# Attention and feed-forward on eight cores: the last five softmax turns move to DMA, and a weight load is cut into eight

**Trace summary.** How to read it: one execution, slowest core, us unless ns; L and a number is a source line. 1 busy time by engine, 2 the same in 40 slices (tenths; PEclk the granted TensorE clock), 3 DMA queues, 4 the chain that set the end, 5 groups by cost and what they waited for, 6 DMA issues and landing times.

```text
span 1419.6 us, 19556 instructions; the slowest of 8 cores (1415.8 to 1419.6 us)
## 1 busy us (share of the span) xinstructions
PE 1375.0 (97%) x6756; PEld 647.2 (46%) x6888; DVE 669.1 (47%) x1174; ACT 363.3 (26%) x633; POOL 43.1 (3%) x59
## 2 busy tenths in 40 slices
PE   7799999999999999999999999999999999999996
PEld 4344444444444454444444444444444444444443
DVE  2265565555553473363363264254265255246245
ACT  3243333333332243203103203202202302301300
POOL 1010010000010010000000000000000000000000
PEclk9899999999999999999999999999999999999999
DMA  9999989988666267041032032032023023012102
GB/s 172 191 190 173 152 145 155 131 171 142 147 120 140 53 208 237 1 127 52 1 104 74 1 105 75 1 104 75 1 79 100 1 67 106 7 37 76 36 21 84
DMA packets 100512, 137.06 MB, mean 97 GB/s; under 512 B 58176, under 2 KB 64448, under 8 KB 99392
## 3 DMA queue, kind: packets, MB, share of 16 engines
q1 hardware_dynamic: 79056, 89.65, 23.5%
q0 software_dynamic: 21360, 46.14, 19.1%
HBM read 113.89 MB, written 46.14 MB: 113 GB/s over the span
## 4 chain that ended last, share of the span: by engine, by line
PE 89%; DMA 6%; DVE 2%; issue 1%; POOL 0%; ACT 0%; DVEq 0%; SPq 0%; ACTq 0%; POOLq 0%
PE pD L305 31%; PE pS L417 15%; PE pO L417 15%; PE pD L285 11%; PE pD L296 7%; PE pD L314 7%; DMA wq<-w_qkv 3%; DMA pwT<-pw 2%; PE pO L360 1%; PE pS L335 1%; DMA xs<-x 0%; DVE pS L580 0%; DVE cc L582 0%; POOL wq L824 0%; PE pT L346 0%
## 5 line engine op out<-in xcount | busy, mean ns | idle before, releaser
L640 DVE TENSOR_TENSOR hsb<-hrl 128x512 bf16<-128x512 bf16 x256 | 108.1, 425 | 292.0 <-ACT hrl L440 291.9
L440 ACT ACTIVATE hrl<-pD 128x512 bf16<-128x512 f32 x256 | 153.0, 598 | 351.1 <-PE pD L305 344.3
L285 PE MATMUL pD<-xnT,wq 128*128 128x512 bf16 x993 | 224.2, 379 | 5.4 <-DMA wq<-w_qkv 3.2
L305 PE MATMUL pD<-xnc,fcA 128*128 128x512 bf16 x1006 | 222.7, 379 | 0.9
L305 PE MATMUL pD<-xnc,fcB 128*128 128x512 bf16 x1004 | 221.3, 379 | 1.1
L305 PEld LDWEIGHTS pD<-xnc,fcB 128*128 128x128 bf16 x1024 | 100.4, 98 | 120.7
L305 PEld LDWEIGHTS pD<-xnc,fcA 128*128 128x128 bf16 x1024 | 99.8, 98 | 119.8
L285 PEld LDWEIGHTS pD<-xnT,wq 128*128 128x128 bf16 x1024 | 97.6, 98 | 111.8 <-issue 4.4
L296 PE MATMUL pD<-wq,xnT 128*128 128x512 bf16 x512 | 121.2, 386 | 9.4 <-DMA wq<-w_qkv 6.1
L522 ACT ACTIVATE gsb<-acc 128x1024 bf16<-128x1024 bf16 x32 | 33.8, 1056 | 336.6 <-DVE acc L694 336.6
L314 PE MATMUL pD<-wo,oT 128*128 128x512 bf16 x506 | 114.6, 379 | 1.7 <-ACT oT L476 1.3
(11 more groups left out here) (64 smaller groups left out, 801.2 us busy)
## 6 DMA issues: line engine op xcount, KB each, us to landing
xi<-x SPq DMA_DIRECT2D x32, 512.0 KB, 5.2
out<-xi SPq DMA_DIRECT2D x32, 512.0 KB, 3.2
xt<-x SPq DMA_DIRECT2D x24, 512.0 KB, 7.2
xn_sc<-xnT POOLq DMA_DIRECT2D x8, 1024.0 KB, 8.0
st_sc<-stt SPq DMA_DIRECT2D x32, 256.0 KB, 3.8
wpr_sc<-w_projT POOLq DMA_DIRECT2D x16, 512.0 KB, 8.2
xnc<-xn_sc SPq DMA_DIRECT2D x8, 1024.0 KB, 9.0
sti<-st_sc SPq DMA_DIRECT2D x32, 256.0 KB, 5.4
```

Of the source, the lines that this page charges most:

```text
L285: mm = E.matmul(bank[:], A["wq"][:, base: base + 128], xnT[:, kc, c0: c0 + 512], start=(kc == 0), stop=(kc == 7))
L305: mm = E.matmul(bank[:], A["fcA" if part < 16 else "fcB"][:, w0: w0 + 128], A["xnc"][:, x0: x0 + 512], start=(kc == 0), stop=(kc == 7))
L440: E.activation(dst, pD[n % 3][:], AF.Relu if kind == "fc" else AF.Copy).then_inc(a_d, 1)
L640: E.tensor_tensor(A["hsb"][:, c0: c0 + 512], hr, hr, ALU.mult).then_inc(v_h, 1)
```

**Starting point.**

| | before |
|---|---|
| time, median of 3 runs | 1420.4 us (1420.31 to 1420.56) |
| time of the profiled execution, its span | 1421.12 us, 1419.6 us |
| spans of the 8 cores | 1415.8 to 1419.6 us |
| TensorE busy | 1375.0 us, 97% of the span |
| VectorE, ScalarE, GpSimd busy | 47%, 26%, 3% |
| granted TensorE clock, mean of each core | 0.993 to 0.996 |
| chain that ended last | PE 89%, DMA 6%, DVE 2%, issue 1% |

**Task.**

```python
xn = layernorm(x)
# attention in windows of 4 rows, stride 2, 8 heads of 128
qkv = xn @ w_qkv
win = qkv[:, idx]                      # idx: starts 0, 2, 4, ...; 4 rows each
q, k, v = split(win)
attn = softmax(einsum('bnqhd,bnkhd->bnhqk', q, k) * C ** -0.5)
y = einsum('bnhqk,bnkhd->bnqhd', attn, v) @ w_out + b_out
s = zeros.at[:, idx].add(y)
# feed-forward
h = square(relu(xn @ W_fc.T)); y = h @ W_proj.T
for _ in range(5): mem = 0.9 * mem + y - (mem > 1); spikes += mem > 1
out = x + s * silu(spikes / 5)
```

**Patch.** Steps 28 to 32 leave `ON_PE`, so their weights are turned by the DMA transpose of the SyncE queue (`turn_weights` there); TensorE's transposes and ScalarE's copies for them fall away, and `attend` and `spread` wait for the DMA instead. The load of `fcB` was four transfers of 1 MB, all issued when the last v was done; now it is eight of 512 KB, two after the first product of each of steps 29 to 32. The loads of the projection weights stand behind it in GpSimd's order, unchanged.

```diff
 FILL = {28: 2, 29: 3, 30: 3, 31: 3, 32: 3}
-ON_PE = (0, 1, 28, 29, 30, 31, 32)
+ON_PE = (0, 1)
 EARLY = range(29, NA)
...
                     if kc == 0 and w == 0 and part in (0, 16):
-                        E.wait_ge(d_fa, 128) if part == 0 else E.wait_ge(d_fb, 64)
+                        E.wait_ge(d_fa if part == 0 else d_fb, 128)
...
         E.wait_ge(p_d, done_with(("v", NA - 1, 1)))
         E.wait_ge(d_cf, 16 * 8)
-        for b in range(4):
-            E.dma_start(fcB[:, 2 * b: 2 * b + 2, :], fc_sc[:, 2 * b: 2 * b + 2, :]).then_inc(d_fb, 16)
+        for b in range(8):
+            if b % 2 == 0:
+                step_begins(29 + b // 2)
+            k0, c0 = 2 * (b // 2), 1024 * (b % 2)
+            E.dma_start(fcB[:, k0: k0 + 2, c0: c0 + 1024], fc_sc[:, k0: k0 + 2, c0: c0 + 1024]).then_inc(d_fb, 16)
         E.wait_ge(d_cp, 16 * 16)
```

**Estimate beforehand.** TensorE was taken to bound steps 28 to 32, its chain of waits almost without a gap. 1420.4 us less 2.2 for the removed turns plus 2.2 for the last transfer's wait gave 1420.4 us, range 1418.1 to 1424.8.

**After the run.** The edit cost 1.0% of the run time.

The changed kernel takes 1434.5 us (median of 4 runs, 1433.7 to 1438.0) against 1420.5 us: ratio 1.0102, interval 1.0089 to 1.0115, so 14 us slower. The profiled execution took 1434.8 us. Executions with a low clock on one die are left out of all times and ratios, and as both of the run that holds back only the largest load were of that kind, its undisturbed cores 4 to 7 alone are read.

What follows compares the result with a forecast made beforehand.

Steps and rivals of the forecast that it cites:

- the size of the last landing: Step 32: its weights' DMA transfer lands an estimated 10.3 us after issue, against 8.1 us available; a wait of about 2.2 us.
- the rival load: Step 32: projection weights, about 7 MB, queue from the same moment behind the last megabyte, with DMA engines already full.
- the loss: Step 32: TensorE waits about 2.2 us for the last transfer, all of it paid at the end.
- the gain: Steps 28 to 32: five turns of eight transposes leave TensorE, 5 x 0.45 = 2.2 us.
- The strongest contrary case: Step 32: transfer slows like the stores, lands after 15 us, waits 6.9 us; 1425.1 us. Slower by over 0.2%: 0.21.
- steps 28 to 31 would be in time: Steps 28 to 31: product with V comes 8 to 9 us after the weights are written; no wait expected.

**Why the prediction was wrong.**

It forecast no change, 1420.4 us: 2.2 us gained on TensorE by leaving out five turns (the transposes of a step's softmax weights), and 2.2 us lost because the last turn, now a DMA transfer, would land 10.3 us after its issue, 2.2 us after TensorE needs it.

**The main cause.** The changed kernel takes 14 us more because the DMA turn of step 32, the last of the attention, stands beside nearly 8 MB of weight loads and lands after 20.5 us, where it has 7.9 us; TensorE waits 12.9 us for it. With the projection weights (6.8 MB) held until that turn had landed, the wait was gone, and the stretch from the product of step 27 to the first use of the second half of the feed-forward weights went from 68.7 to 71.3 us down to 55.1 us, on all eight cores (56.74 us before the change). With step 32's turn alone put back on TensorE it was 55.5 us.

**The step that failed: the size of the last landing.** The place, the direction and the rival load were named rightly; 10.3 us was not: it was 20.5. The prediction gives no working for 10.3. The value lies inside the landings of the same transfers early in the kernel, 4.4 to 12.2 us (their middle is 8.3), and it is the one that makes the loss equal to the gain. There the DMA engines were just as full by their busy share (1.13 from 105 to 125 us, 1.01 from 535 to 545). But a busy share does not tell how much work stands beside a transfer. From 112 to 115 us the two kinds of queue in the kernel before moved (packets, MB, share; q1 is SyncE's, with the turns, q0 GpSimd's, with the loads):

```profile
q1 hardware_dynamic: 566, 0.14, 74.8%
q0 software_dynamic: 125, 0.24, 58.4%
```

There the loads come 512 KB at a time, so the turns met 125 packets of the loads for 566 small ones; in step 32 after the change the two alternated, 330 to 332 in 4 us. The Trainium skill ("DMA: Bandwidth & Descriptors", section "Queues, rings and completion order") has engines switch between queues packet by packet, and the trace agrees. With about 4 MB beside the turn instead of nearly 8 it landed after 13.9 to 15.8 us; behind the last 1 MB of the feed-forward weights only, after 5.0 to 5.5 us; alone it took 3.1 us. The strongest contrary case that the prediction named, a landing of 15 us and 1425.1 us, came nearer, but it too was scaled from landings beside other loads, and it lay outside the stated range (up to 1424.8).

The 20.5 us have two parts: some 5 us in which the turn had been issued and moved nothing, and 15 us in which its 1,054 packets passed. The first could be read before the change. A turn issued at 244.90 us there landed after 11.4 us, with 1.5 MB from GpSimd issued some 4 us before it; from 244 to 247 and from 247 to 250 only GpSimd's queue moved packets, and SyncE's moved its first after 251.

```profile
244.90 1.26 SPq L769 DMA_TRANSPOSE pwT<-pw  x1
...
q0 software_dynamic: 158, 0.46, 97.8%
...
q0 software_dynamic: 120, 0.25, 99.6%
```

For the second, the pace of a load stood there too: from 500 to 504 us it moved 321 packets, 80 per us, so a thousand packets that each let one of the load's pass need about 13 us.

```profile
q0 software_dynamic: 321, 1.25, 103.5%
```

With the 6 us before the first packet that is some 19 us, an estimate made afterwards, against 18.9 to 21.2 measured. That the two queues alternate one for one was shown only after the change.

**A term that was left out: the clock.** After 12 us of idling TensorE's granted clock was at 0.50, and the product and the output projection behind the wait took 7.3 us instead of 4.2. That is 3.0 us on top of the wait, all of it on the path that set the end. Wait and clock are 15.9 us; the stretch of the slowest core grew by 14.4, as some 1.5 us of the gain were still there.

**The gain was right in kind and too large.** Five turns were counted at 0.45 us, 2.2 us. Where nothing was late, the stretch became 1.65 us shorter; four turns without the last returned 1.2 us, 0.3 each. In steps 29 to 32 the two feed-forward products at the start of the step took 3.8 us instead of 3.62, some 0.7 us in all, where 0.6 are missing: TensorE now arrives earlier, and the second product seems to wait for the PSUM bank (one of three that these products share in turn) that VectorE frees with the first of two bias additions. Step 31 before and after the change (start, us, instruction):

```profile
524.04 3.62 PE L305 MATMUL pD<-xnc,fcA 128*128 128x512 bf16 x16
524.71 1.28 DVE L633 SCALAR_TENSOR_TENSOR stt<-bo,pD 128x512 bf16<-128x512 f32 x2
...
522.16 3.82 PE L305 MATMUL pD<-xnc,fcA 128*128 128x512 bf16 x16
523.26 1.28 DVE L633 SCALAR_TENSOR_TENSOR stt<-bo,pD 128x512 bf16<-128x512 f32 x2
```

The first addition, 0.68 us long, ends 1.35 us after the products begin before the change and 1.78 us after it; the second product is due after half of 3.62, 1.81 us. This last point is read from the traces alone; no run took that wait away. And a gain of 1.65 us, 0.12% of the time, lies inside the intervals of whole-kernel times (0.9980 to 1.0002 in the run that shows it), so only the stretch shows it.

**What the split of the load did.** Alone it changed nothing (ratio 0.9998, 0.9988 to 1.0008). Beside the DMA turns it matters: without it the turn of step 28 falls into the old burst of loads, landing after 20.4 us and stopping TensorE for 13.1 us, and the kernel takes some 22 us more than before instead of 14. The prediction's reading that steps 28 to 31 would be in time was right, thanks to it: their turns landed after 3.1 to 6.9 us. The price is that the loads now all stand at step 32: its turn waited 7.4 us with the turns alone and 12.9 us with the split.

**What stays open.** What keeps back a turn's first packet: some 5 us in step 32, 6 us for the turn at 244.90 us before the change, 2 us behind 1 MB, 1 us alone; and whether the size of the load's packets sets the pace, since loading in half columns left them at 3.8 KB.

**What to carry to other kernels.**

A transfer of many small packets that the critical path waits for should not be issued beside a deep queue of large loads: its delay follows from how many large packets it will meet, up to one for each of its own, and from the time until its first packet moves, not from the DMA engines' busy share nor from the median landing of its kind. Before work is moved from an engine to DMA, list what is queued at that moment and until when; if a bulk load has slack, as the projection weights had here, let it wait for the small transfer. And a new wait of TensorE can cost more than its length: behind the 12.9 us here the next matmuls ran at the granted clock of 0.50 and took 3.0 us more.

**What the runs showed of the hardware that was not expected.**

A turn of 128 x 1024 bf16 values by DMA is over a thousand packets of about 250 bytes. Beside a load from another queue they alternated one for one with its packets of about 4 KB (330 to 332 in 4 us), and before that first packet the turn stood for 1 us alone, 2 us behind 1 MB and 5 us beside about 4 and nearly 8 MB. It landed 3.1 us after its issue alone, 5.0 to 5.5 us behind 1 MB, 13.9 to 15.8 us beside about 4 MB and 18.9 to 21.2 us beside nearly 8 MB. A load cut into pieces of half the length kept its packets at 3.8 KB.
